# Moving token lists into the projection and loading expert weights in two halves, in an attention and mixture-of-experts block

## What was changed

The projection writes the lists of three experts for 12 tiles (and of expert 0 for the last four), 40 instead of 28. Four of expert 1 are still written as the expert stage starts. The 84 that remain are put in one sequence and written seven for each of the first two steps of six experts, three ahead of the addition of results and four behind it. The load of an expert's weights is cut into two halves of three pieces. The first is issued in the first step, once the three pieces that it overwrites are split; the second in the second step. The waits of SyncE and ScalarE follow this.

```diff
+FIRST = 3
+PER_STEP = 7
...
+def expert_half(dram, stage, e, i):
+
+    fc, proj = expert_weights(dram, stage, e)
+    half = PIECES // 2
+    if i == 0:
+        return ((fc[0][:, 0:half], fc[1][:, 0:half]),)
+    return ((fc[0][:, half:], fc[1][:, half:]), proj)
...
-            sp.wait_ge(listed, 16 * (2 * NT - LATE))
+            sp.wait_ge(listed, 16 * (FIRST * (NT - LATE) + LATE))
...
-                    for e in range(1 if T >= NT - LATE else 2):
+                    for e in range(1 if T >= NT - LATE else FIRST):
                         list_tokens(nc, dram, const, T, e).then_inc(listed, 16)
...
-        w_loaded = [sem(f"{k}_loaded") for k in ("c_fc", "c_proj")]
+        w_loaded = [sem(f"half{i}_loaded") for i in range(2)]
...
-                    sp.wait_ge(listed, e * (16 * NT) + LATE * 16)
+                    sp.wait_ge(listed, e * (16 * 2 * PER_STEP) + LATE * 16)
...
+            rest = [(T, 2) for T in range(NT - LATE, NT)] + [(T, e) for e in range(FIRST, E) for T in range(NT)]
+
+            def list_more(e, k, i, j):
+
+                at = (2 * e + k) * PER_STEP
+                for T, of in rest[at + i:at + j]:
+                    list_tokens(nc, dram, const, T, of).then_inc(listed, 16)
+
             def body(g, e, k):
                 pool.wait_ge(x_turned, g + 2)
                 pool.sem_inc(passed, 1)
                 gather(g + 2)
+                if k is not None:
+                    list_more(e, k, 0, 3)
                 if not (isinstance(g, int) and g == 0):
                     add(g - 1)
-                if k is not None and e + 2 < E:
-                    for T in range(k * NT // 2, (k + 1) * NT // 2):
-                        list_tokens(nc, dram, const, T, e + 2).then_inc(listed, 16)
-                    if k == 1:
-                        pool.wait_ge(w_ready, (e + 1) * PIECES)
-                        for i in range(2):
-                            pool.dma_start(*expert_weights(dram, stage, e + 2)[i]).then_inc(w_loaded[i], 16)
+                if k is not None:
+                    list_more(e, k, 3, PER_STEP)
+                    if e + 2 < E:
+                        pool.wait_ge(w_ready, e * PIECES + (k + 1) * (PIECES // 2))
+                        for dst, src in expert_half(dram, stage, e + 2, k):
+                            pool.dma_start(dst, src).then_inc(w_loaded[k], 16)
...
-                    elif c in (0, FC_PIECES):
-                        act.wait_ge(w_loaded[c // FC_PIECES], e * 16 - 16)
+                    elif c == 0:
+                        act.wait_ge(w_loaded[0], e * 16 - 16)
+                    elif c == PIECES // 2:
+                        act.wait_ge(w_loaded[1], e * 32 - 32)
```

## The computation

```python
scores = softmax(xf @ w_gate); weights, idx = top_k(scores, 2)
# each token's rows are put into the blocks of its two experts
h = einsum('ecd,edf->ecf', exp_x, c_fc)          # 512 -> 1536
a, g = split(h, 2, axis=-1)
exp_out = einsum('ecf,efd->ecd', silu(a) * g, c_proj)   # 768 -> 512
out = sum over a token's two experts of weight * exp_out
x = x + out
```

## Baseline

| what | value |
|---|---|
| median of 3 runs | 1838.64 us |
| profiled execution, its own time | 1835.65 us |
| span of its trace | 1833.9 us |
| busy share PE, DVE, ACT, POOL | 91%, 58%, 48%, 33% |
| granted TensorE clock, mean | 0.957 |
| projection's last list to the first gather of the experts | 1274.35 to 1282.11 us |
| expert stage in the trace | about 1282 to 1834 us |
| one undisturbed expert step (result matmuls at 1480.18 to those at 1493.90) | 13.72 us |
| q0: bytes moved | 45.79 MB |
| expert weights `c_fc` and `c_proj`, each load | 3072 KB and 1536 KB |

### One profiled run, no edit

The page is one execution under the profiler, slowest core; times in us unless marked ns, Lnnn a source line. Parts: engine busy times, 40 slices in busy tenths (PEclk is TensorE's granted clock), DMA queues, the critical chain, the costliest instruction groups (busy, mean ns, idle before and its releaser), DMA issues. The chain is left out here.

```text
span 1833.9 us, 30100 instructions
## 1 busy us (share of the span) xinstructions
PE 1659.8 (91%) x11237; PEld 1473.5 (80%) x11238; DVE 1070.9 (58%) x2362; ACT 871.6 (48%) x1886; POOL 608.0 (33%) x826
## 2 busy tenths in 40 slices
PE   6899999999999999999999997996877797979797
PEld 3798998989999989999989996775655586857585
DVE  6577777677777677677677667476322322414231
ACT  4465565656556556556556555253322222313221
POOL 4123232233232232322323332354444534425211
PEclk9899999999999999999999998897888898989899
DMA  6010010010010100100100002773545525242422
GB/s 237 1 45 9 6 44 9 9 42 9 17 36 6 33 21 9 38 13 9 44 6 9 16 9 72 252 168 74 132 127 134 131 35 135 38 126 35 137 35 40
DMA packets 68317, 107.70 MB, mean 59 GB/s; under 512 B 20864, under 2 KB 43280, under 8 KB 68160
## 3 DMA queue, kind: packets, MB, share of 16 engines
q1 hardware_dynamic: 50368, 59.84, 11.7%
q0 software_dynamic: 17248, 45.79, 10.6%
q10 hardware_dynamic: 576, 0.40, 0.1%
HBM read 82.55 MB, written 23.45 MB: 58 GB/s over the span
## 5 line engine op out<-in xcount | busy, mean ns | idle before, releaser
L1714 PE MATMUL ps_h<-w,x_rowsT 128*128 128x512 f32 x1152 | 280.0, 401 | 1.4 <-DVE x_rowsT L1661 1.4
L1250 DVE TENSOR_TENSOR pT_l<-ps_ring,pT_h 125x448 fp32r<-125x448 f32 x384 | 237.8, 619 | 64.6 <-ACT pT_h L1137 64.0
L1084 POOL TENSOR_TENSOR prob<-ipa_exp,rsum 112x8 f32<-112x8 f32 x128 | 26.0, 203 | 725.8 <-DVE rsum L1283 725.8
L1714 PEld LDWEIGHTS ps_h<-w,x_rowsT 128*128 128x128 f32 x1152 | 215.9, 190 | 52.7 <-DVE x_rowsT L1661 1.8
L1393 PE MATMUL ps_ring<-ident,prob 112*125 112x112 f32 x1536 | 230.0, 273 | 2.2 <-DVE pT_l L1250 1.0
L1088 POOL TENSOR_SCALAR prob<-prob,rsum 112x746 f32<-112x746 f32 x256 | 228.1, 904 | 0.0
L1169 ACT ACTIVATE prob<-ps_s,nmax 112x746 f32<-112x746 f32 x256 | 226.3, 886 | 0.0
L1393 PEld LDWEIGHTS ps_ring<-ident,prob 112*125 112x125 f32 x1536 | 209.3, 190 | 6.2 <-issue 3.2
L1137 ACT CAST pT_h<-ps_ring 125x448 fp32r<-125x448 f32 x384 | 207.0, 540 | 10.4 <-PE ps_ring L1393 1.9
L1411 PE MATMUL ps_ring<-pT_h,V 125*128 125x224 f32 x768 | 182.2, 282 | 26.9 <-DVE pT_l L1250 25.8
L1371 PE MATMUL ps_ring<-ctxT_h,weights 128*128 128x376 f32 x768 | 205.2, 348 | 1.3 <-DVE ctxT_l L1232 1.3
(11 more groups left out here) (206 smaller groups left out, 3155.4 us busy)
## 6 DMA issues: line engine op xcount, KB each, us to landing
stage<-in_L_ffn_c_fc POOLq DMA_DIRECT2D x6, 3072.0 KB, 13.2
stage<-in_L_ffn_c_proj POOLq DMA_DIRECT2D x6, 1536.0 KB, 16.4
oT_scratch<-oT SPq DMA_DIRECT2D x64, 112.0 KB, 2.3
weights<-oT_scratch SPq DMA_DIRECT2D x8, 896.0 KB, 6.2
stage<-in_L_ffn_c_fc SPq DMA_DIRECT2D x2, 3072.0 KB, 16.7
ctx_flat<-in_ctx SPq DMA_DIRECT2D x16, 375.0 KB
x_flat<-in_x SPq DMA_DIRECT2D x8, 448.0 KB, 13.3
x_ring<-in_x SPq DMA_DIRECT2D x8, 448.0 KB, 9.1
```

The lines of the kernel that those rows point to most:

```text
L1250: last = nc.vector.tensor_tensor(pT[1][at], ps[0:KC, 0:4 * TQ].rearrange("p (c n) -> p c n", c=4), pT[0][at].bitcast(F32), ALU.subtract)
L1714: mm = nc.tensor.matmul(ps_h[:, j], xT[:, a, c], W1[buf][:, m, c, j * 512:(j + 1) * 512], start=(n == 0), stop=(n == 3 * XC - 1))
```

## Measured

Slower: a run takes 1.9% more time than it did.

The changed kernel takes 1873.11 us (median of 4, 1872.25 to 1873.56), against 1838.45 us for the kernel before, timed beside it. The ratio is 1.0192, with a 95% interval of 1.0173 to 1.021: 34.7 us slower, where 1777 us had been forecast.

The account below looks back on a forecast made before the run. TensorE's waits for rows held up by expert loads bound the expert stage: some 88 us with the slower clock, of which 24 stay, gaining about 64. 1838.6 - 64 + 2 for the projection = 1777 us, range 1761 to 1800.

Parts of the forecast that it names:

- What bounds the stage: Expert stage: TensorE stops only for late gathered rows, 75.7 us in 11 waits, nearly all from GpSimd's six expert loads.
- The slower clock behind each stop: Expert stage, TensorE after a stop: 18 result matmuls take 5.68 us instead of 4.20; estimated 2 us for each stop.
- When the gather goes out: GpSimd in an expert's two loading steps: gathers about 14.7 and 15.5 us apart, taken from GpSimd's own work.
- How long a half load holds the gather: Gather's queue in the expert stage: a half load delays the gather behind it about 8 us; 12 stops of 1.5 us.
- The projection: Projection: twelve more lists mostly fit where GpSimd waits 2.86 us for VectorE; 2 us added.
- The way to the other side: Expert stage: GpSimd too slow, each of twelve half loads late, two 5.5 us stops per expert, 1847 us; slower chance 0.03.

## Afterwards

### Why the prediction was wrong

**The main cause.** The change puts three token lists ahead of the addition of results in GpSimd's order, and SyncE fetches the next step's token numbers (1 KB) only once that addition has landed. In the kernel before this fetch went out 1.6 to 4.1 us ahead of each load of expert weights. With the change it goes out 1.1 to 6.1 us behind the load of half an expert's weights, in eleven of twelve cases. Beside that load it takes 9.0 and 8.6 us in one expert and at most 10.5, instead of 1.7, and holds back the gather of the next rows: in that expert the gathers are 26.1 and 25.1 us apart, for a step of 13.7 us of TensorE. As the load is now cut in two, this happens twice for each expert. With only the addition moved back ahead of the lists the kernel took 1817.07 us instead of 1873.11; with only SyncE's fetch taken ahead of its wait for the addition it took 1795.15 us; with both, 1791.46 us. With the three lists ahead and the load whole it took 1849.81 us, and with the load in halves as the only change 1820.5 us. The kernel before took 1838 us.

**What bounds the stage: right.** The prediction said that TensorE stops only for late rows, and that nearly all of it hangs on the loads of expert weights. That held: from 1290 us on its waits for rows are 75.7 us in 11 in the kernel before, 95.1 us in 12 in the changed one, and 27.4 us in 9 in the one with the fetch taken ahead, which is 2.3% faster than the kernel before.

**The slower clock behind each stop: right, and it hit the other way.** The estimate was 2 us a stop, from 18 result matmuls that take 5.68 us instead of 4.20. After the change TensorE is busy 13.9 us longer in the expert stage with the same matmuls and six more long stops, 2.3 us for each. The Trainium skill, "TensorE: Matmul & The Clock Gate", Part 1, says that a gate lets through half or all of the clock by how busy the engine has been; the trace agrees, with its 0.67 between half and all just behind a stop and its 1.00 once the engine has been busy.

**When the gather goes out: the step that failed.** The prediction took it from GpSimd's own work, 14.7 and 15.5 us from gather to gather. The work was not longer than that (14.4 us, both times), but the gather also needs the token numbers, and their fetch was left out of the sum, though the kernel before has it in plain view: a steady gather there waits some 8 us for `x_token`. What had to be asked is what moving the addition by three lists does to whoever waits for it. The answer was 9.9 to 13.3 us of idle GpSimd behind eleven of the twelve half loads.

**How long a half load holds the gather: mis-sized.** 8 us were taken as half of the whole load's 15.77. Where a gather really stands behind a half load, it took 10.3 to 14.0 us with the fetch taken ahead (12.57 in one expert), and 10.3 to 11.6 with the addition moved back ahead of the lists as well. Twelve stops of 1.5 us, 18 us in all, had been allowed for; in these two runs the waits are 27.4 and 27.7 us, the longest 6.4. I estimate that these 10 us are the larger part of what lies between 1791 us and the 1777 forecast.

**The projection: about right.** 2 us were added for twelve more lists in it; the first gather of the experts went out 3.3 us later (1285.45 for 1282.11). The lists' new distribution alone, with seven instead of eight in each of the two steps and the load whole, made the kernel 0.4% faster (1832.35 us).

**The way to the other side: right in shape, wrong in cause and size.** The prediction named two stops for each expert, of 5.5 us, and 1847 us. There are indeed two for each of the six experts, but of 7.9 us on average, and from the fetch, not from a GpSimd that is too busy. Its chance, 0.03, was far too low for a change that reordered GpSimd's queue while two steps in a row were already longer than TensorE's.

### What to carry to other kernels

Before an asynchronous operation is moved behind others, list who waits for its landing, and follow them to the next thing that they start: here a 1 KB fetch two engines away. A small fetch on which a gather depends is better started before a large load than just behind it, even though it has a queue of its own; here that was worth 78 us. Cutting a load in two makes two times at which a small transfer can collide with it; while the fetch still waited for the addition, it paid (15 to 18 us) where the fetch was ahead of one of the two loads, and cost 23 us where it was ahead of neither.

### What the hardware showed that was not expected

A fetch of 1 KB on SyncE's queue took 1.69 us alone and 9.00, 8.56 and 7.70 us beside a half load of 2.3 MB that GpSimd had issued on another queue, and 10.72 us beside a whole one. In the changed kernel the one of 9.00 us landed at 1453.28, about when the half load did (issued at 1441.73, median time to landing of that load 11.5 us). The Trainium skill, "DMA: Bandwidth & Descriptors", section "Issuing engines are not separate DMA queues", says that transfers of all issuing engines run on the same 16 DMA engines and interleave; the runs agree that a queue of its own does not shield a small transfer, and add the price, some 6 to 9 us.

With the fetch taken ahead, the gathers issued directly behind a half load landed 10.3 to 14.0 us after their issue, as far as the chain or a stop of TensorE shows it; in the kernel before, those directly behind a whole load landed 15.5 to 16.8 us after theirs. Half the bytes did not halve the wait. What the rest consists of was not tried.
